# Test-time-training attention and SwiGLU on one core: first two chunks as units of their own, a shorter warm-up, a new order, and y kept in PSUM

## The edit

Preparation is now done in units: chunks 0 and 1 are units of one chunk each, and the other 15 units are pairs as before. Chunk 1 is loaded from ScalarE's queue, chunk 0 from SyncE's. The warm-up is 4 products before the first transpose and 5 after it, then 2 more later (before: 20, 2 and 2); it needs only the `warm` tile, which is now filled first. y is no longer copied to SBUF: the first residual (`write_x2`) reads it in its PSUM bank, so the next `chain_e` in that bank waits for the residual (`x2_done`) and no longer for the copy (`y_done`). `xn3` gets buffers of its own. The order of all four compute engines is written out anew from beginning to end, and the former loops are gone.

The diff, cut to its core:

```diff
+    UNITS = [range(0, 1), range(1, 2)] + [range(n, n + GC) for n in range(GC, CHUNKS, GC)]
...
-        y = [sb(f"y{c}", [P, GC, D]) for c in range(GROUPS)]
-        xn3 = y
+        xn3 = [sb(f"xn3{c}", [P, GC, D]) for c in range(GROUPS)]
...
             load_x(0)
...
-            load_x(1)
+            for u in range(2, 6):
+                load_x(u)
...
+            g.memset(warm[:], 2.0 / P).then_inc(consts, 1)
             g.memset(ident[:], 0.0).then_inc(consts, 1)
...
-            g.memset(warm[:], 2.0 / P).then_inc(consts, 1)
...
-            def take_y(b, j):
+            def square_y(b, j):
                 act.wait_ge(y_psum, b * GC + (j + 1))
                 square_sum(2, b, j, ps_y[j][:, 0, :])
-                s.activation(y[b][:, j, :], ps_y[j][:, 0, :], ACT.Identity).then_inc(y_done, 1)
...
+            for n in UNITS[1]:
+                act.dma_start(X[:, n, :], x_rows[:, :, n, :]).then_inc(x_loaded[1], 16)
...
             def write_x2(c, j=None):
                 dve.wait_ge(rstd_done[2], nth(c, j))
-                dve.wait_ge(y_done, c * GC + chunks(j).stop)
...
-                    v.scalar_tensor_tensor(out=X[:, n, :], in0=y[c][:, i, :], scalar=rstd[2][:, n:n + 1],
+                    v.scalar_tensor_tensor(out=X[:, n, :], in0=ps_y[i][:, 0, :], scalar=rstd[2][:, n:n + 1],
                                            in1=X[:, n, :], op0=ALU.mult, op1=ALU.add).then_inc(x2_done, 1)
...
             def chain_e(b, j):
                 n = b * GC + j
-                pe.wait_ge(kt_done, b + 1)
+                u, i = place(n)
+                pe.wait_ge(kt_done, u + 1)
...
-                reached(pe, y_done, n + 1 - GC)
+                reached(pe, x2_done, n + 1 - GC)
...
-            pe.wait_ge(consts, 6)
-            keep_warm(20)
-            setup(0)
+            pe.wait_ge(consts, 1)
+            keep_warm(4)
             x_transposed(0)
-            keep_warm(2)
+            keep_warm(5)
             gram(0)
+            x_transposed(1)
+            setup(0)
             setup(1)
+            gram(1)
             keep_warm(2)
             n_squared(0)
-            x_transposed(1)
+            n_squared(1)
             t_first(0)
-            gram(1)
+            x_transposed(2)
             t_second(0)
...
```

and the end of TensorE's order, where the last two groups' products now interleave:

```diff
-            gate_up(14, 0)
-            xn3_transposed(15, 0)
-            gate_up(14, 1)
-            gate_up(14, 2)
-            down(14, 0)
-            down(14, 1)
-            xn3_transposed(15, 1)
+            gate_up(14, 0)
+            gate_up(14, 1)
+            gate_up(14, 2)
+            down(13, 0)
+            xn3_transposed(15, 0)
+            down(13, 1)
+            xn3_transposed(15, 1)
             gate_up(15, 0, 0)
             gate_up(15, 1, 0)
             gate_up(15, 2, 0)
             gate_up(15, 0, 1)
             gate_up(15, 1, 1)
+            down(14, 0)
+            down(14, 1)
             gate_up(15, 2, 1)
             down(15, 0)
             down(15, 1)
```

More of the change, by code:

```diff
@@ L153, in ttt_swiglu_kernel, with tgn, pq, before_in_bank @@
         ps_down = psum("ps_down", [P, 4, P])
[L156 to L164, removed]
+        def tgn(u):
+            return ps_ffn[0] if u in EARLY else ps_tgn
+        def pq(u):
+            return ps_ffn[1] if u in EARLY else ps_pq
+        def before_in_bank(u):
+            return max([0] + [n + 1 for n in range(u) if (n in EARLY) == (u in EARLY)])
+        def pairs(u):
+            return range(len(UNITS[u]))
+        def cols_of(u):
+            return slice(UNITS[u].start, UNITS[u].stop)
+        def place(n):
+            u = next(i for i, chunks_of in enumerate(UNITS) if n in chunks_of)
+            return u, n - UNITS[u].start
         def tile_bank(c, t, j):
@@ L258, in _ @@
             sp.dma_start(down_i[:], w_down).then_inc(ffn_params_loaded, 16)
-            for i in range(2, len(LOADS)):
-                load_x(i)
+            for u in range(6, len(UNITS)):
+                load_x(u)
             def store(n):
@@ L337, in _ @@
+            shift_xn(4)
+            rstd_of_x(6)
             inverse_root(0, 3)
[L338 removed]
             inverse_root(1, 2)
[L340 to L341 removed]
+            i_plus_nt(5)
+            rstd_of_x(7)
+            shift_xn(5)
+            rstd_of_x(8)
             inverse_root(1, 3)
[L343 removed]
             inverse_root(2, 2)
[L345 to L351, removed]
@@ new lines, in _ @@
+            square_ffn(0)
+            square_y(4, 0)
+            evict_kt(6)
+            silu_tile(2, 0)
+            square_y(4, 1)
+            silu_tile(2, 1)
+            evict_nsq(8)
+            write_xn(10)
+            evict_xt(9)
+            silu_tile(2, 2)
+            evict_q(7)
+            evict_e(5, 0)
+            write_xn(11)
+            evict_x3hi(3)
+            square_x2(4)
+            evict_e(5, 1)
+            square_y(5, 0)
+            square_ffn(1)
+            evict_kt(7)
@@ new lines, in _ @@
+            square_y(5, 1)
+            evict_nsq(9)
+            silu_tile(3, 0)
+            evict_xt(10)
+            silu_tile(3, 1)
+            evict_e(6, 0)
+            evict_q(8)
+            square_x2(5)
+            evict_x3hi(4)
+            silu_tile(3, 2)
+            evict_e(6, 1)
+            square_ffn(2)
+            evict_kt(8)
+            square_y(6, 0)
+            square_y(6, 1)
+            evict_nsq(10)
+            write_xn(12)
+            silu_tile(4, 0)
+            silu_tile(4, 1)
@@ new lines, in _ @@
+            square_x2(6)
+            evict_e(7, 0)
+            evict_q(9)
+            evict_xt(11)
+            square_ffn(3)
+            evict_x3hi(5)
+            evict_e(7, 1)
+            square_y(7, 0)
+            silu_tile(4, 2)
+            evict_kt(9)
+            evict_nsq(11)
+            square_y(7, 1)
+            write_xn(13)
+            evict_xt(12)
+            silu_tile(5, 0)
+            evict_q(10)
+            silu_tile(5, 1)
+            evict_e(8, 0)
+            square_x2(7)
@@ new lines, in _ @@
+            silu_tile(5, 2)
+            evict_x3hi(6)
+            square_y(8, 0)
+            evict_e(8, 1)
+            write_xn(14)
+            square_y(8, 1)
+            evict_kt(10)
+            square_ffn(4)
+            evict_nsq(12)
+            silu_tile(6, 0)
+            evict_e(9, 0)
+            silu_tile(6, 1)
+            evict_q(11)
+            evict_xt(13)
+            square_x2(8)
+            evict_e(9, 1)
+            silu_tile(6, 2)
+            evict_x3hi(7)
+            square_y(9, 0)
@@ new lines, in _ @@
+            square_y(9, 1)
+            evict_kt(11)
+            write_xn(15)
+            square_ffn(5)
+            evict_e(10, 0)
+            silu_tile(7, 0)
+            evict_nsq(13)
+            evict_q(12)
+            silu_tile(7, 1)
+            evict_e(10, 1)
+            evict_xt(14)
+            square_y(10, 0)
+            silu_tile(7, 2)
+            square_y(10, 1)
+            evict_kt(12)
+            evict_x3hi(8)
+            square_x2(9)
+            square_x2(10)
+            evict_e(11, 0)
@@ new lines, in _ @@
+            evict_nsq(14)
+            silu_tile(8, 0)
+            square_ffn(6)
+            silu_tile(8, 1)
+            evict_q(13)
+            evict_e(11, 1)
+            evict_xt(15)
+            square_y(11, 0)
+            silu_tile(8, 2)
+            square_y(11, 1)
+            evict_x3hi(9)
+            evict_kt(13)
+            square_ffn(7)
+            silu_tile(9, 0)
+            silu_tile(9, 1)
+            evict_e(12, 0)
+            square_x2(11)
+            evict_q(14)
+            evict_nsq(15)
@@ new lines, in _ @@
+            evict_e(12, 1)
+            silu_tile(9, 2)
+            square_y(12, 0)
+            evict_x3hi(10)
+            square_y(12, 1)
+            evict_kt(14)
+            write_xn(16)
+            silu_tile(10, 0)
+            square_ffn(8)
+            silu_tile(10, 1)
+            evict_e(13, 0)
+            evict_q(15)
+            evict_xt(16)
+            square_x2(12)
+            silu_tile(10, 2)
+            evict_x3hi(11)
+            evict_e(13, 1)
+            square_y(13, 0)
@@ new lines, in _ @@
+            first_product(6)
+            update_u(3, 1)
+            write_xn3(2)
+            h_tile(1, 0)
+            write_x2(3)
+            h_tile(1, 1)
+            x_stats(13)
+            update_u(4, 0)
+            h_tile(1, 2)
+            second_product(6)
+            write_x3lo(2)
+            x_stats(14)
+            write_m(8)
+            write_n(8)
+            update_u(4, 1)
+            h_tile(2, 0)
+            write_xn3(3)
+            h_tile(2, 1)
+            first_product(7)
@@ new lines, in _ @@
+            write_x2(4)
+            write_result(0)
+            write_n(9)
+            update_u(5, 0)
+            second_product(7)
+            write_x3lo(3)
+            h_tile(2, 2)
+            write_m(9)
+            x_stats(15)
+            x_mean_var(13)
+            x_mean_var(14)
+            x_stats(16)
```

(280 more changed lines are left out.)

854 lines of the change are left out of this document (457 added, 397 removed).

## What the kernel has to compute

```python
def attn(x, W0, Wkv, bkv, eta):
    b, s, d = x.shape
    v = jnp.einsum('bsd,ed->bse', x, Wkv[d:, :]) + bkv[d:]
    scale = 2.0 / (b * d)
    def step(W, inp):                 # one step per position, 256 in a row
        xt, vt = inp
        y = xt @ W.T
        err = y - vt
        gW = scale * (err.T @ xt)
        return (W - eta * gW, y)
    ...                               # scan over the positions, y stacked
def ffn(x, w_gate, w_up, w_down):     # weights are int32, times 1/127
    return (silu(x @ wg.T) * (x @ wu.T)) @ wd.T

x = x + layernorm(attn(layernorm(x), W0, Wkv, bkv, eta))
x = x + layernorm(ffn(layernorm(x), w_gate, w_up, w_down))
```

## Where the time went without the edit

| what | value |
|---|---|
| time, median of 3 runs | 135.58 us (135.4 to 135.6) |
| time of the profiled execution | 135.75 us |
| span of its trace | 134.0 us |
| TensorE (PE) busy | 126.0 us (94%) |
| VectorE (DVE) busy | 92.5 us (69%) |
| ScalarE (ACT) busy | 97.5 us (73%) |
| GpSimd (POOL) busy | 87.9 us (66%) |
| PE busy from 30 to 60 us | 29.96 of 30.00 us |
| PE busy from 10 to 14 us | 3.60 of 4.00 us |
| PE busy from 118 to 124 us | 4.79 of 6.00 us |
| share of PE in the chain that ended last | 90% |

### One profiled run, no edit

How to read it: one execution, slowest core, us unless ns; L and a number is a source line. 1 busy time by engine, 2 the same in 40 slices (tenths; PEclk the granted TensorE clock), 3 DMA queues, 4 the chain that set the end, 5 groups by cost and what they waited for, 6 DMA issues and landing times.

```text
span 134.0 us, 3706 instructions
## 1 busy us (share of the span) xinstructions
PE 126.0 (94%) x1098; PEld 122.2 (91%) x1098; DVE 92.5 (69%) x372; ACT 97.5 (73%) x425; POOL 87.9 (66%) x195
## 2 busy tenths in 40 slices
PE   4998999999999999999999999999999999987970
PEld 4996889999999999999999999999999999866960
DVE  0557675858959595959696878778676585876451
ACT  4025567998979797979797979797977887876440
POOL 6323776796787868777777878696959345584231
PEclk9999999999999999999999999999999999999999
DMA  0373333300000101010101010101010101001111
GB/s 24 79 214 112 102 105 100 98 17 7 0 0 5 39 0 42 5 39 2 39 0 44 0 44 2 39 0 46 0 42 0 44 0 39 20 20 46 39 39 39
DMA packets 10242, 5.14 MB, mean 38 GB/s; under 512 B 880, under 2 KB 10224, under 8 KB 10224
## 3 DMA queue, kind: packets, MB, share of 16 engines
q1 hardware_dynamic: 10224, 4.92, 13.3%
HBM read 2.82 MB, written 2.10 MB: 37 GB/s over the span
## 4 chain that ended last, share of the span: by engine, by line
PE 90%; ACT 3%; DVE 2%; POOL 1%; issue 1%; POOLq 0%
PE ps_down L936 16%; PE ps_ffn L925 7%; PE ps_ffn L923 7%; PE ps_chain L902 6%; PE ps_down L871 6%; PE ps_y L895 6%; PE ps_y L905 5%; PE ps_pq L990 5%; PE ps_tgn L953 5%; PE ps_tgn L960 5%; PE ps_pq L968 4%; PE ps_pq L975 4%; PE ps_ffn L1004 3%; PE ps_pq L982 3%; PE ps_tgn L947 2%
## 5 line engine op out<-in xcount | busy, mean ns | idle before, releaser
L300 POOL TENSOR_TENSOR rstd<-meansq_eps,neg_half 128x2 f32<-128x2 f32 (+1 forms) x51 | 36.1, 707 | 4.0
L936 PE MATMUL ps_down<-downT,h 128*128 128x128 f32 x180 | 24.6, 277 | 0.4 <-DVE X L703 0.3
L936 PEld LDWEIGHTS ps_down<-downT,h 128*128 128x128 f32 x180 | 22.2, 192 | 1.1 <-DVE X L703 0.8
L626 DVE SCALAR_TENSOR_TENSOR h<-ps_ffn,silu 128x256 f32<-128x256 f32 (+1 forms) x48 | 19.4, 405 | 5.2 <-ACT silu L386 5.0
L386 ACT ACTIVATE silu<-ps_ffn 128x256 f32<-128x256 f32 (+1 forms) x48 | 18.1, 379 | 4.6 <-PE ps_ffn L925 2.1
L297 POOL TENSOR_TENSOR meansq_eps<-meansq,eps_col 128x2 f32<-128x2 f32 (+1 forms) x51 | 10.0, 196 | 14.1 <-ACT squares L381 13.8
L923 PE MATMUL ps_ffn<-x3hi,gateT 128*128 128x256 f32 (+1 forms) x48 | 17.2, 359 | 0.7 <-DVE h L626 0.7
L406 ACT ACTIVATE xn<-X,shift,rstd 128x128 f32<-128x128 f32 x32 | 14.1, 494 | 4.4 <-POOL shift L311 4.4
L675 DVE TENSOR_TENSOR TT<-ps_pq,TT 64x128 f32<-64x128 f32 x14 | 4.0, 283 | 17.6 <-PE ps_pq L982 17.6
L381 ACT ACTIVATE squares<-ps_down 128x128 f32<-128x128 f32 x30 | 8.0, 274 | 10.9 <-PE ps_down L936 10.9
L315 POOL TENSOR_SCALAR xs<-xn 128x256 f32<-128x256 f32 x16 | 13.7, 859 | 0.0
(11 more groups left out here) (152 smaller groups left out, 377.3 us busy)
## 6 DMA issues: line engine op xcount, KB each, us to landing
X<-L_attn_x_dram SPq DMA_DIRECT2D x32, 64.0 KB
out_dram<-X SPq DMA_DIRECT2D x32, 64.0 KB
gate_i<-L_ffn_w_gate_dram SPq DMA_DIRECT2D x1, 192.0 KB, 2.8
up_i<-L_ffn_w_up_dram SPq DMA_DIRECT2D x1, 192.0 KB, 2.9
down_i<-L_ffn_w_down_dram SPq DMA_DIRECT2D x1, 192.0 KB, 3.6
w_rows<-L_attn_W_dram SPq DMA_DIRECT2D x1, 64.0 KB, 2.3
w_rows<-L_attn_Wkv_dram SPq DMA_DIRECT2D x1, 64.0 KB, 2.1
eta_col<-L_attn_eta_dram SPq DMA_DIRECT2D x1, 0.5 KB, 2.4
```

Of the source, the lines that this page charges most:

```text
L300: g.tensor_tensor(rstd[i][:, cols], meansq_eps[i][:, cols], neg_half[:, js], ALU.pow).then_inc(rstd_done[i], 1)
L626: v.scalar_tensor_tensor(out=h[ffn_buffer(c)][t][:, chunks(j), :], in0=tile_bank(c, t, j)[:, up, :], scalar=QSCALE * QSCALE, in1=silu[ffn_ ...
L936: last = mm(down_rows(c, j), h[ffn_buffer(c)][t][:, j, :], downT[:, t, :], start=(t == 0), stop=(t == HT - 1))
```

## A guess before measuring

TensorE was taken to bound the kernel, with no idle time between the opening and the last 20 us, so only the ends could pay: 135.6 - 1.5 (opening) - 0.6 (tail) = 133.5 us, range 132.0 to 135.1.

## Timing with the edit

The kernel now needs 1.1% less time.

The changed kernel takes 134.09 us (median of 4, 133.77 to 134.40) against 135.59 us before: ratio 0.9891, 95% interval 0.9865 to 0.9917, so 1.5 us faster. Timed once more, beside the last three experiments, it took 134.43 us against 135.52 us: ratio 0.9923 (0.9901 to 0.9944).

What follows compares the result with a forecast made beforehand.

Steps and rivals of the forecast that it cites:

- largest term: Opening: first Gram product moves from 10.33 us to about 7.8 to 8.9 us; 1.5 us kept as gain.
- faster was forecast: Whole kernel: chance of faster 0.83, within 0.2% 0.05, slower 0.12.
- The earlier start: Opening: warm-up holds TensorE until 9.41 us, xn is there at 7.37 us; first transpose can start about 3 us earlier.
- The single chunk: Opening: one chunk, loaded first and with half of each step, should have xn near 6.0 to 6.3 us.
- The five warm-up products between the transpose and the Gram product: Opening: ten instructions ahead of the first Gram product, 1.1 us at the fast pace or 2.2 us slow.
- the way in which the time could end slower: Opening: TensorE, idle after four warm products, stays slow until 12 us or later; with longer bank hold 136.3 us; slower 0.12.
- The tail: Kernel end: other products fill TensorE's waits for h, 0.28 and 0.38 us, and similar waits nearby; 0.6 us gain.
- y in PSUM, and the longer hold on its bank: ScalarE's y copy is off the path: 0; next chain product waits for the residual, several products between: 0.

Runs made afterwards that it cites:

- the last three experiments: Changed kernel with y copied to SBUF again, 134.47 us; with 11 and 2 warm-up products instead of 4 and 5, 132.54 us; and unaltered, 134.43 us.

## Looking back

### Why the prediction was right in its total and wrong in its largest term

**Main cause of the measured outcome.** The kernel is bound by TensorE (busy 126.0 of 134.0 us before and 121.8 of 132.1 us after, and from 30 to 110 us 79.96 and 80.00 of 80.00 us), and it got faster by 1.5 us (135.59 to 134.09 us) because the first two chunks are prepared as units of one chunk, and because the new order loses less time at the end. With the old warm-up in the changed kernel, a pair in place of the two single chunks took 134.92 us and the single chunks 133.66 us: the single units are worth 1.3 us. With the pair and the old warm-up, so that only the new order, y in PSUM and the loading from two queues were left of the change, it was 134.92 us against 135.55 us before: 0.6 us. The traces put this into the last 24 us: with 142 instructions of TensorE left at 110 us the kernel before took 24.0 us to the end, and the new order with 141 left took 23.2 us. The shorter warm-up goes the other way and costs 0.4 us or more: with the old one put back the changed kernel took 133.66 us.

**The total, 133.5 us, range 132.0 to 135.1 us.** 134.09 us lies in the range, and faster was forecast. The sum had two terms, 1.5 us for the opening and 0.6 us for the tail. The measured gain is 1.5 us for both, so about 0.9 us are left for the opening. That it came so near is in part luck: the single chunks gave 1.3 us, which the prediction had not priced by themselves, and this covered the loss by the shorter warm-up, which it had counted as a gain.

**The earlier start.** The prediction said that the warm-up holds TensorE until 9.41 us while the first xn (the normalised x) is there at 7.37 us, so that an earlier first transpose pays. This step failed. The new warm-up alone, put into the kernel before, started the transposes 2 us earlier and made it slower, 136.46 us against 135.55 us (ratio 1.0086, 1.0059 to 1.0112). The old warm-up put back into the changed kernel gave 133.66 us, 0.4 us or more faster than with the new one. With a pair first, old against new warm-up was 134.92 against 136.87 us. All three say the same, the shorter warm-up costs. The second alone would not carry it: its ratio (0.9854, 0.9827 to 0.9882) overlaps with the first timing of the changed kernel (0.9865 to 0.9917), and only the second timing, on another chip, lies clear of it (0.9901 to 0.9944). Start times aren't work: the first transpose at 5.88 us and the Gram product behind it ran at 0.21 us an instruction, and the pace changed to 0.11 us only at about 10.6 us. TensorE had been idle from 3.1 to 5.9 us. In the nine traces the two go together: in the four with unbroken warm-up until the first transpose the pace changed between 5.5 and 8.5 us, in the five with 2.7 to 4.3 us of idle time ahead of it between 9.8 and 12.4 us. With that idle time filled by warm-up products, and the transpose at nearly the same place (5.73 us), the pace changed at 5.7 us and the kernel took 132.54 us, against 134.43 us for the changed kernel on the same chip. These 1.9 us are more than the whole change gains. They are not all idle time, though: three warm-up products fewer stood behind the transpose, 1.3 us at the slow pace, and no run separates the two.

All nine traces start at the slow pace, about 0.21 us an instruction, and the moment of the change varies: 40 equal instructions from the same start took 6.25, 7.65 and 7.68 us.

**The single chunk.** The prediction had half of each step, xn near 6.0 to 6.3 us and the first Gram product at 7.8 to 8.9 us. The Gram product came at 8.49 us, as forecast, and xn at 5.83 us, a little earlier still. Not each step halved: the one that writes xn went from 0.88 to 0.50 us, but GpSimd's root before it only from about 0.71 to 0.56 us, and 0.7 us came from the load, with which VectorE could start at 3.62 us in place of 4.34 us. And I counted the single chunks mainly for the earlier start. With the start held by the old warm-up in both cases, the way from the first transpose to the first product of the serial chain was still 6.42 us with single chunks and 7.50 us with a pair. The shorter steps of a single chunk are the gain.

**The five warm-up products between the transpose and the Gram product.** The prediction had 1.1 us for them at the fast pace or 2.2 us at the slow one. They were slow, 2.13 us. The earlier trace rows has 0.11 us an instruction for the fast pace, but for the warm-up only a mean of 0.19 us; the 2.2 us were an estimate of mine. I named the slow pace as the way in which the time could end slower (136.3 us, a number without a sum behind it, if the slow pace lasted until 12 us or later). That is nearly what the changed kernel with a pair first did: slow to about 12 us, and 136.87 us. The mechanism was seen and stood on the wrong side of the sum: as a risk, when the first trace already had about 31 warm-up instructions at the slow pace and so its price.

**The tail.** The prediction had 0.6 us, since other products would fill two waits for h (the hidden rows of the SwiGLU), 0.28 and 0.38 us, and similar ones. The order, y in PSUM and the two queues together measured 0.6 us, and the two traces say 0.7 us for what lies behind 110 us. But the size was met and not the way. All waits of TensorE on record from 110 us on fell from 1.2 to 1.0 us only, and one for h of 0.48 us is among those left. TensorE gained about 1.2 us up to its last product, so most of it in spacings that are not on record as waits. And 0.5 us went again behind the last product, where GpSimd works off three roots in a row, since the products of group 14 had been moved between those of group 15. That this backlog is the cause of the 0.5 us is read from the chain of waits; no run took it away.

**y in PSUM, and the longer hold on its bank.** The prediction had 0 for both. By the medians that is so: with y copied again it was 134.47 us, against 134.43 us. But both times are spread (133.62 to 135.45 us with the copy), and the one trace with the copy lost 0.5 us between 30 and 110 us, with TensorE idle for 0.2 us of it. So leaving out the copy may be worth up to 0.5 us within the new order.

**What stays open.** Which moves of the new order give the gain in the last 24 us, as no run has the new tail alone. How the 1.9 us of the filled idle time divide between the earlier change of pace and the fewer products behind the transpose. Whether the copy of y costs anything. And how much of the spread between executions (133.23 to 134.91 us with the old warm-up in the changed kernel) is the moment of the change of pace: it was seen in nine executions only, two of them of the changed kernel.

### What to carry to other kernels

Before you count an earlier start of TensorE as a gain, divide the time of the first products by their number (here 0.21 us an instruction against 0.11 us later). A start at the slow pace may be worth nothing: here transposes 2 us earlier came with a kernel 0.9 us slower. And idle time ahead of it may be worth less than products without use: here filling 2.75 us of it, with three products fewer behind the transpose, gave 1.9 us. Here the better place for these was ahead of the first useful one and not behind it. Where a latency chain opens a kernel, split its first unit of work: here two half units gave 1.3 us with no fewer products. Compare openings by how many useful instructions are done at some later time (here 0.11 us of span each), not by when the first one starts. And count what is left at a time near the end: two orders with the same number left, and different times to the end, differ in their tails.

### What the runs showed of the hardware that I had not expected

- The pace changed at about 5.5 and 8.4 us in executions with the same 40 warm-up instructions from 1.76 us on, so after 3.7 or 6.7 us of unbroken work. With 2.1 us of work, 2.7 us of idle time and work again it changed 9.6 us and more than 10.2 us after the first product in two traces of the changed kernel (at about 10.6 us and after 11.2 us of the span), and 8.7 us after it with y copied. With 4.0 and 4.3 us of idle time, in the changed kernel with a pair first and in the kernel before with the new warm-up, it changed at about 12 and 12.4 us of the span.
- In one execution it fell again: it had changed to the fast pace at 5.7 us, and after a stretch from 8 to 10 us with TensorE busy 1.37 us of 2, the granted clock was 0.50 from 12 to 14 us and 1.00 from 16 us on. That execution was 0.8 us slower than the median of its kernel.
- The column of the granted clock doesn't show the first slow stretch: it says 1.00 where ten instructions take 2.13 us, 0.21 us each, and later ones take 0.11 us each. The readings of the pace in this case go by the durations.
